# A selective-scan block on eight cores: the fourth of each four states meets C on GpSimd, softplus in three ScalarE passes, row sums from the evictions

### Which function is being tuned?

```python
xn = _layernorm(x)                                        # x: (8, 4096, 1024)
x  = x + attn(xn) + ffn(xn)

def attn(x):
    x_s, z, B_s, C_s, dt = split(x @ W_in.T)              # 2048, 2048, 16, 16, 64
    x_s = silu(causal_conv4(x_s) + conv_b)
    dt  = softplus(dt @ W_dt.T + b_dt)
    A   = -exp(A_log)                                     # (2048, 16)
    # scan over tokens, for every channel d and state n:
    #   h = exp(dt * A) * h + dt * B * x_s ;  y = sum_n h * C
    y   = (scan(...) + x_s * D) * silu(z)
    out = x + y @ W_out.T
    return layernorm(out) * ln_g + ln_b

def ffn(x):
    return (x @ CB.T) * (SCB / 127) + bias
```

### What was edited?

Of each four states the first three go on as before. The fourth ("kept") is not transposed: GpSimd multiplies `hb` in place with C, which has been written to memory as rows and read back to all 128 partitions (`Cbc`), and TensorE adds the product to `pY` with the identity. Softplus is made from Exp, GpSimd's minimum, Ln, plus a Relu of the argument less 40. The row sum of the output norm is taken from the accumulators of the two evictions, so that ScalarE's second pass over `rr` goes. On GpSimd the row statistics of the output norm move behind the sum and product of dt.

```diff
-NH = 4
+NT = 12
+NH = 3
+        def kept(n):
+            return n % 4 == 3
+        def hb_of(g):
+            return (0, 4)[g // 4 % 2] if kept(g % NS) else 1 + g % 4
...
-        hb = sb("hb", [128, NH, T], BF16)
-        hT = [sb("hT_" + c, [128, NTB, 128], BF16) for c in "abcd"]
+        hb = sb("hb", [128, 5, T], BF16)
+        hT = [sb("hT_" + c, [128, NTB, 128], BF16) for c in "abc"]
...
SyncE
+            def cbc_load(w, k):
+                sync.wait_ge(qCS, 16 * NTB * (w + 1))
+                if w >= 1:
+                    sync.wait_ge(gH, 4 * (NJ * w - 1) + k + 1)
+                src = h_C[w, k:k + 1, :].to_broadcast([128, T])
+                sync.dma_start(out=Cbc[:, k, :], in_=src).then_inc(qCB, 16)
...
-                    if s >= 0:
+                    if s >= 0 and not kept(n):
                         turn_h(16 * s + n)
...
TensorE
+            def do_y_kept(b):
+                tensor.wait_ge(gH, b + 1)
+                for h in range(2):
+                    hs = slice(h * 512, (h + 1) * 512)
+                    ins = tensor.matmul(pYt[:, hs], identb[:], hb[:, hb_of(4 * b + 3), hs], start=False, stop=(b % 4 == 3))
+                ins.then_inc(pYK, 1)
...
-                    if 0 <= 16 * s + n - LAG:
+                    if 0 <= 16 * s + n - LAG and not kept((n - LAG) % NS):
                         do_y(16 * s + n - LAG)
+                    if s >= 0 and n in (8, 13):
+                        do_y_kept(4 * s + (n - 8) // 5)
+                    if s >= 1 and n in (1, 2):
+                        do_y_kept(4 * s - 3 + n)
...
ScalarE
                             scalar.activation(out=ff[:, 0:512], in_=(M0, M1)[n], func=AF.Identity, scale=st1[:, qp // 2, 2:3],
-                                              bias=st1[:, qp // 2, 1:2]).then_inc((aOA, aOB)[n], 1)
+                                              bias=st1[:, qp // 2, 1:2],
+                                              accum_out=st2[:, 6 + qp % 2:7 + qp % 2]).then_inc((aOA, aOB)[n], 1)
                     if n == 4 and s >= 1:
-                        scalar.wait_ge(pY, 16 * s)
+                        scalar.wait_ge(pY, NT * s)
+                        scalar.wait_ge(pYK, 4 * s)
...
-                        scalar.activation(out=ysb[:], in_=pM[:], func=AF.Abs, bias=bdt[:, pj:pj + 1]).then_inc(aV, 1)
+                        scalar.activation(out=ysb[:], in_=pM[:], func=AF.Exp, bias=bdt[:, pj:pj + 1]).then_inc(aV, 1)
...
-                        scalar.activation(out=dtu[:], in_=pM[:], func=AF.Relu, bias=bdt[:, pj:pj + 1]).then_inc(aFR, 1)
+                        scalar.activation(out=dtu[:], in_=pM[:], func=AF.Relu, bias=bdt40[:, pj:pj + 1]).then_inc(aFR, 1)
                     if n == 9 and more:
-                        scalar.wait_ge(aV, 2 * p + 1)
-                        scalar.activation(out=ysb[:], in_=ysb[:], func=AF.Exp, scale=-1.0).then_inc(aV, 1)
-                        scalar.wait_ge(aV, 2 * p + 2)
+                        scalar.wait_ge(gMN, p + 1)
                         scalar.activation(out=dt[p % 2][:], in_=ysb[:], func=AF.Ln, bias=cns[:, 2:3]).then_inc(aDT, 1)
...
-                        stats(rr[:], st2, nst).then_inc(aS2, 1)
-                        nst += 1
+                        scalar.activation(out=xn[:], in_=rr[:], func=AF.Square, accum_out=st2[:, 1:2]).then_inc(aS2, 1)
...
GpSimd
+            def times_C(b):
+                s, k = divmod(b, 4)
+                gpsimd.wait_ge(vS, 4 * b + 4)
...
+                h = hb[:, hb_of(4 * b + 3), :]
+                gpsimd.tensor_tensor(out=h, in0=h, in1=Cbc[:, k, :], op=ALU.mult).then_inc(gH, 1)
...
+                if s >= 1:
+                    times_C(4 * s - 1)
...
-                if j == 0 and 1 <= s < NSTEP:
-                    build(w, 14, 20)
...
+                if 0 <= s < NSTEP:
+                    times_C(4 * s)
+                if j == 0 and 1 <= s < NSTEP:
+                    build(w, 14, 20)
                 if turn:
                     build(w + 1, 3, 6)
-                if t2 is not None:
-                    gpsimd.wait_ge(aS2, t2 + 1)
-                    row_stats(st2, gT2)
-                    seq += 1
                 if more:
+                    gpsimd.wait_ge(aV, p + 1)
+                    gpsimd.tensor_scalar(out=ysb[:], in0=ysb[:], scalar1=math.exp(40.0), scalar2=None, op0=ALU.min).then_inc(gMN, 1)
                     gpsimd.wait_ge(aDT, p + 1)
...
                     gpsimd.tensor_tensor(out=dtu[:], in0=dt[p % 2][:], in1=ut[:], op=ALU.mult).then_inc(gDTU, 1)
+                if 0 <= s < NSTEP:
+                    times_C(4 * s + 1)
+                if t2 is not None:
+                    gpsimd.wait_ge(aS2, t2 + 1)
...
+                    row_stats(st2, gT2)
...
+                if 0 <= s < NSTEP:
+                    times_C(4 * s + 2)
```

More of the change, by code:

```diff
@@ L66, in sb @@
             return ent(nc.sbuf_tensor(name, shape, dtype))
-        pX, pY, pXS, pCV, pDT, pLN, pZ, pOU, pT = [sem(n) for n in (
-            "pX", "pY", "pXS", "pCV", "pDT", "pLN", "pZ", "pOU", "pT")]
+        pX, pY, pYK, pXS, pCV, pDT, pLN, pZ, pOU, pT = [sem(n) for n in (
+            "pX", "pY", "pYK", "pXS", "pCV", "pDT", "pLN", "pZ", "pOU", "pT")]
         aC, aE, aXS, aU, aDT, aZ, aYS, aOA, aOB, aST, aRS, aSM, aS2, aR2, aSQ, aV, aFR = [sem(n) for n in (
@@ L74, in build_nc @@
             "vC", "vS", "vK", "vTI", "vXN", "vBD", "vR", "vT2", "vO")]
-        gK, gHU, gDT, gDTU, gYG, gBD, gTI, gXN, gR, gT2, gO, gSEQ, gXB, gFF, gLN, gDD, gCD = [sem(n) for n in (
-            "gK", "gHU", "gDT", "gDTU", "gYG", "gBD", "gTI", "gXN", "gR", "gT2", "gO", "gSEQ", "gXB", "gFF", "gLN", "gDD", "gCD")]
+        gK, gHU, gDT, gDTU, gYG, gBD, gTI, gXN, gR, gT2, gO, gSEQ, gXB, gFF, gLN, gDD, gCD, gH, gMN = [sem(n) for n in (
+            "gK", "gHU", "gDT", "gDTU", "gYG", "gBD", "gTI", "gXN", "gR", "gT2", "gO", "gSEQ", "gXB", "gFF", "gLN", "gDD", "gCD", "gH", "gMN")]
         qC, qCW, qWS, qXW, qXL, qLN, qWx, qWz = [sem(n) for n in (
@@ L180, in later_phase, with t_count, carry_of @@
             return ("x", s + 2) if s + 2 < NSTEP else (None, None)
+        def kept(n):
+            return n % 4 == 3
+        def t_count(g):
+            s, n = divmod(g, NS)
+            return NT * s + 3 * (n // 4) + n % 4
+        def hb_of(g):
+            return (0, 4)[g // 4 % 2] if kept(g % NS) else 1 + g % 4
+        def carry_of(g):
+            j, n = g // NS % NJ, g % NS
+            return j * NS + n // 4 * 4 + hb_of(g) - n // 4 % 2
         NOQ = (NW - 1) * NJ
@@ L186, in tok, with h_C_of @@
             return slice(i * 128, (i + 1) * 128)
+        def h_C_of(i):
+            return h_C[i // NTB][:, tok(i % NTB)]
         def xin_of(i):
@@ L280, in _ @@
                 sync.dma_start(out=h_xnT[:, :, tok(i)], in_=xnT[:, :, tok(i)]).then_inc(qXS[0], 16)
+                if i >= 1:
+                    sync.wait_ge(aSM, i)
+                    sync.dma_start(out=h_C_of(i - 1), in_=Cev).then_inc(qCS, 16)
+            sync.wait_ge(aSM, NTB)
+            sync.dma_start(out=h_C_of(NTB - 1), in_=Cev).then_inc(qCS, 16)
+            def cbc_load(w, k):
[4 more added lines that the diff above has]
+                sync.dma_start(out=Cbc[:, k, :], in_=src).then_inc(qCB, 16)
             def wo_load(l):
@@ L294, in turn_h @@
             def turn_h(g):
+                tc = t_count(g)
                 sync.wait_ge(vS, g + 1)
[L297 to L299 removed]
+                if tc >= NH:
+                    sync.wait_ge(pY, tc - NH + 1)
+                sync.dma_start_transpose(out=hT[tc % NH][:], in_=hb[:, hb_of(g), :]).then_inc(qH[tc % NH], 16)
             def wx_keep(p):
@@ L322, in wz_load @@
                     sync.dma_start(out=wz[:], in_=h_Wz[p % NJ].rearrange("p (k c) -> p k c", c=128)).then_inc(qWzl, 16)
+            for k in range(4):
+                cbc_load(0, k)
             for s in range(-1, NSTEP):
@@ L340, in _ @@
                 for n in range(NS):
-                    if s >= 0:
+                    if s >= 0 and not kept(n):
                         turn_h(16 * s + n)
+                    if s >= 0 and j == NJ - 1 and w + 1 < NW and n in (10, 14):
+                        cbc_load(w + 1, (n - 10) // 4)
+                    if s >= 1 and j == 0 and n in (2, 6):
+                        cbc_load(w, 2 + (n - 2) // 4)
                     if q is not None and q % 2 == 0 and n in (13, 15):
@@ L349, in _ @@
                         wo_load((n - 5) // 2)
-                    if q is not None and q % 2 == 0 and n == (7 if j == 0 else 1):
+                    if q is not None and q % 2 == 0 and n == (10 if j == 0 else 1):
                         t = q // 2
@@ L396, in _ @@
                         sync.dma_start(out=xnT[:], in_=h_xnT[:, :, (w + 1) * T:(w + 2) * T]).then_inc(qXW, 16)
-                    if n == 14 and ts is not None:
+                    if n == 13 and ts is not None:
                         sync.wait_ge(aSM, ts + 1)
```

(68 more changed lines are left out.)

43 lines of the change are left out of this document (29 added, 14 removed).

### Where does the old version spend its time?

The page is one execution under the profiler, slowest core; times in us unless marked ns, Lnnn a source line. Parts: engine busy times, 40 slices in busy tenths (PEclk is TensorE's granted clock), DMA queues, the critical chain, the costliest instruction groups (busy, mean ns, idle before and its releaser), DMA issues.

```text
span 3185.4 us, 64076 instructions; the slowest of 8 cores (3139.9 to 3185.4 us)
## 1 busy us (share of the span) xinstructions
PE 2287.1 (72%) x21376; PEld 1571.9 (49%) x21376; DVE 2452.0 (77%) x1337; ACT 2244.6 (70%) x2594; POOL 1313.7 (41%) x1176
## 2 busy tenths in 40 slices
PE   2666667767577777777757887877757877778768
PEld 1444445545455555555435555555545555555534
DVE  3777777788687888887757888878767878788756
ACT  4666677668577778887657777877757777678732
POOL 0622322222753443434573344444494444443332
PEclk9877888888788999999878899889888899999879
DMA  6689989997999999999959999999868999998894
GB/s 136 110 155 150 154 156 156 143 144 141 174 175 183 175 182 183 183 199 187 191 109 174 203 200 179 193 187 187 187 128 173 185 173 181 172 169 176 167 203 126
DMA packets 1380896, 537.28 MB, mean 169 GB/s; under 512 B 1319072, under 2 KB 1319328, under 8 KB 1380384
## 3 DMA queue, kind: packets, MB, share of 16 engines
q1 hardware_dynamic: 1358080, 457.08, 78.1%
q0 software_dynamic: 22496, 76.10, 10.5%
HBM read 203.55 MB, written 57.41 MB: 82 GB/s over the span
## 4 chain that ended last, share of the span: by engine, by line
ACT 25%; issue 18%; PE 16%; DMA 15%; DVE 12%; POOL 8%; SPq 5%; ACTq 1%; DVEq 0%; POOLq 0%
DVE hb L848 11%; DMA hT_c<-hb 6%; PE pM_t L485 6%; PE pY_t L478 3%; ACT dA_a L729 3%; ACT L729 3%; ACT dA_c L729 3%; ACT dA_b L729 3%; SPq L299 3%; POOL CD L937 3%; ACT L692 2%; DMA hT_d<-hb 2%; ACT L683 2%; DMA hT_b<-hb 2%; DMA hT_a<-hb 2%
## 5 line engine op out<-in xcount | busy, mean ns | idle before, releaser
L848 DVE TENSOR_TENSOR_SCAN hb<-dA_a,carry,pX_b 128x1024 bf16<-128x1024 f32 x128 | 298.6, 2333 | 93.8 <-ACT dA_a L729 71.6
L848 DVE TENSOR_TENSOR_SCAN hb<-dA_c,carry,pX_b 128x1024 bf16<-128x1024 f32 x128 | 298.6, 2333 | 85.1 <-ACT dA_c L729 66.0
L485 PE MATMUL pM_t<-xnT,wx 128*128 128x512 bf16 x1024 | 314.6, 451 | 67.9 <-ACT dtu L767 41.2
L848 DVE TENSOR_TENSOR_SCAN hb<-dA_b,carry,pX_b 128x1024 bf16<-128x1024 f32 x128 | 298.6, 2333 | 77.9 <-ACT dA_b L729 66.0
L848 DVE TENSOR_TENSOR_SCAN hb<-dA_a,carry,pX_a 128x1024 bf16<-128x1024 f32 x128 | 299.1, 2337 | 61.9 <-DMA hT_c<-hb 29.0
L848 DVE TENSOR_TENSOR_SCAN hb<-dA_b,carry,pX_a 128x1024 bf16<-128x1024 f32 x128 | 299.1, 2337 | 59.0 <-DMA hT_c<-hb 25.4
L848 DVE TENSOR_TENSOR_SCAN hb<-dA_c,carry,pX_a 128x1024 bf16<-128x1024 f32 x128 | 299.1, 2337 | 53.7 <-DMA hT_c<-hb 29.0
L485 PE MATMUL pM_t<-xnT,wz 128*128 128x512 bf16 x1024 | 285.4, 416 | 9.8 <-ACT ff L744 9.8
L459 PE MATMUL pX_b<-BD,dtuT_a 128*128 128x128 bf16 x2048 | 169.8, 230 | 136.3 <-DVE hb L848 136.3
L729 ACT ACTIVATE dA_b<-dt_b,A_neg 128x1024 f32<-128x1024 bf16 x171 | 195.9, 1146 | 99.2 <-DVE hb L848 98.8
L459 PE MATMUL pX_b<-BD,dtuT_b 128*128 128x128 bf16 x2048 | 174.2, 234 | 124.0 <-DVE hb L848 124.0
(11 more groups left out here) (198 smaller groups left out, 5834.2 us busy)
## 6 DMA issues: line engine op xcount, KB each, us to landing
ygt<-h_yg SPq DMA_DIRECT2D x28, 512.0 KB, 5.2
xres<-x POOLq DMA_DIRECT2D x28, 512.0 KB, 8.4
wo_a<-h_WoU SPq DMA_DIRECT2D x25, 512.0 KB, 4.8
wo_b<-h_WoU SPq DMA_DIRECT2D x25, 512.0 KB, 4.8
wo_c<-h_WoU SPq DMA_DIRECT2D x25, 512.0 KB, 4.8
wo_d<-h_WoU SPq DMA_DIRECT2D x25, 512.0 KB, 5.0
wo_e<-h_WoU SPq DMA_DIRECT2D x25, 512.0 KB, 4.9
wo_f<-h_WoU SPq DMA_DIRECT2D x25, 512.0 KB, 5.2
```

The lines of the kernel that those rows point to most:

```text
L485: ins = tensor.matmul((M0, M1)[h], wt[:, k, :], xnT[:, k, h * 512:(h + 1) * 512], start=(k == 0), stop=(k == NK - 1))
L848: vector.tensor_tensor_scan(out=hb[:, g % NH, :], data0=dA[g % 3][:], data1=pXt[g % 2][:], initial=first, op0=ALU.mult, op1=ALU.add).then_ ...
```

### How long did it take before?

| | |
|---|---|
| time, median of 3 (us) | 3189.87 (3187.74 to 3211.04) |
| profiled execution: its time / its span (us) | 3186.96 / 3185.4 |
| TensorE busy | 2287.1 us (72%) |
| VectorE busy | 2452.0 us (77%) |
| ScalarE busy | 2244.6 us (70%) |
| GpSimd busy | 1313.7 us (41%) |
| DMA, hardware queue (transposes and SyncE's loads), share of 16 engines' span | 78.1% |
| DMA, software queue (GpSimd's), share | 10.5% |
| mean DMA share from 1000 to 1600 us and from 1600 to 2200 us | 0.97, 0.93 |
| the chain that ended last, by engine | ACT 25%, issue 18%, PE 16%, DMA 15%, DVE 12%, POOL 8% |
| one scan (DVE `hb`) | 2.26 to 2.35 us, 1024 of them |
| VectorE idle before a scan until `hT_a`, `hT_b` or `hT_d` had landed | 47.1 + 37.5 + 30.5 us |
| VectorE idle before a scan until `pX` was made | 85.4 + 15.1 us |
| ScalarE idle before its copy of `pY` to `ysb` | 220.0 us, 64 copies |

### What happened to the run time?

Change in run time: -0.61%.

The changed kernel takes 3172.87 us (median of 17 executions; the kernel before 3187.46 us beside them). The ratio is 0.9939, with a 95% interval of 0.9916 to 0.9962: faster by 0.6%, where 4% was forecast. In some executions the cores of one half of the chip run at a lower granted clock (0.80 against 0.88 in the longest one) and the time is longer; the medians count these executions, the ratios leave out those that were clearly longer by it. The profiled execution's slowest core has a span of 3156.0 us.

A forecast was written before the change was run, and what follows sets the result against it. The prediction took VectorE's 1024 scans, busy 2452 us, to set the pace, with only its idle time to win. Sum: 3190 - 100 - 45 - 10 + 25 = 3060 us, range 2965 to 3150.

The forecast's parts named there:

- fewer transposes: VectorE's 201 us of waits for transposes: removing 256 of 1024 state transposes wins back half, 100 us.
- ScalarE's saved passes: On ScalarE, one pass fewer in 64 steps and in 24 output tiles, 92 us; half counted, 45 us won.
- SyncE's list: In output-tile steps the sum of dt no longer waits behind row statistics, freeing SyncE's in-order list sooner: 10 us won.
- the changes of window: GpSimd's list already full with diagonals at three changes, plus the first window's round trip of C: together 25 us lost.
- the ScalarE term: Gain expected from relieving ScalarE: 45 us for its saved passes and 10 us for SyncE's in-order list.
- its wait hidden: GpSimd's minimum between Exp and Ln, 1.2 us a step, is hidden while ScalarE makes a dA.
- The rival that was named: GpSimd's late fourth-state product holds TensorE: 2 us per step eats the gain, 4 us gives 3315 us; slower 0.08.

### Why was the prediction wrong?

The forecast was 3060 us: 100 us won by fewer transposes, 45 us by ScalarE's saved passes, 10 us by SyncE's list, and 25 us lost at the changes of window. The kernel took 3172.87 us, a ratio of 0.9939.

**The main cause.** The new path of the fourth state alone (GpSimd's product with C in place of the transpose, softplus and row sums as before) gave a ratio of 0.9735 (0.9681 to 0.9789), a gain of 2.65% or 84 us. The two parts that were to relieve ScalarE then took back 2.0%, 65 us, instead of adding 55 us. The step that failed is the ScalarE term (45 us for the saved passes, 10 us for SyncE's list), in its sign: each of the two parts saved a pass and put in its place a wait of ScalarE for GpSimd, which holds everything behind it in ScalarE's list. The profiled execution of the whole change is 50 us longer than that of the new path alone: 29 us at the changes of window, by the minimum, and 36 us in the odd steps of the two middle windows (those in which an output tile is finished), by the moved row statistics, less 10 us in the odd steps of the last window. The softplus with GpSimd's minimum, added alone to the new path, gave 0.9854; the row sums with the row statistics moved gave 0.9907; both together 0.9939. The losses do not simply add up.

**The minimum.** The forecast took 1.2 us for it, from an add and multiply on the same shape, and called its wait hidden. It took 2.77 us. In an undisturbed even step the kernel before does this on ScalarE (start us, us, engine, line, operation):

```profile
1872.79 1.05 ACT L770 ACTIVATE ysb<-ysb 128x1024 f32<-128x1024 f32 x1
1873.93 1.15 ACT L772 ACTIVATE dt_a<-ysb,cns 128x1024 bf16<-128x1024 f32 x1
```

and the changed one, in the same step, on GpSimd and ScalarE:

```profile
1871.09 2.77 POOL L1133 TENSOR_SCALAR ysb<-ysb 128x1024 f32<-128x1024 f32 x1 [1.72 <-ACT ysb L841]
...
1873.95 1.15 ACT L847 ACTIVATE dt_a<-ysb,cns 128x1024 bf16<-128x1024 f32 x1 [0.99 <-POOL ysb L1133]
```

The Ln starts where it started before, in both kernels 17 us after the step's copy of pY (at 1856.85 and 1856.93 us): 1.05 us of work became 0.99 us of waiting. In such a step the saved pass is worth nothing; the loss comes at the changes of window. There GpSimd still has diagonals for the next window to build ahead of the minimum, as the timeline of the changed kernel shows:

```profile
807.17 1.11 ACT L841 ACTIVATE ysb<-pM_t,bdt 128x1024 f32<-128x1024 f32 x1 [0.69 <-POOL sz_a L1116]
...
810.91 3.77 POOL L1009 TENSOR_TENSOR BD<-identb,CB_b 128x1024 bf16<-128x1024 bf16 x2
814.65 1.90 POOL L1017 TENSOR_TENSOR CD<-identb,CB_b 128x1024 bf16<-128x1024 bf16 x1
816.52 1.90 POOL L1009 TENSOR_TENSOR BD<-identb,CB_b 128x1024 bf16<-128x1024 bf16 x1
818.39 1.90 POOL L1017 TENSOR_TENSOR CD<-identb,CB_b 128x1024 bf16<-128x1024 bf16 x1
820.28 2.76 POOL L1133 TENSOR_SCALAR ysb<-ysb 128x1024 f32<-128x1024 f32 x1
823.14 1.15 ACT L847 ACTIVATE dt_a<-ysb,cns 128x1024 bf16<-128x1024 f32 x1 [12.81 <-POOL ysb L1133]
```

The Exp that feeds the minimum began at 807.17 us; the minimum began 13 us later, and the Ln waited 12.81 us at the head of ScalarE's list with every dA behind it. With the new path alone the six steps around the changes took 340.7 us, of which VectorE waited 36 us for dA and 116 us in all before its scans; the softplus with the minimum added to it made 368.7 us, with 80 us and 145 us (my sums of its waits). The same kernel in three passes without the minimum took 344.6 us there, and its ratio was 0.9762 against 0.9854. The Trainium skill, page "Perfetto Trace Analysis", section "Tensor Engine Instruction (MATMUL, LD_WEIGHTS)", calls the execution queues of ScalarE, VectorE and GpSimd strict FIFO; the 12.81 us, in which ScalarE did nothing else, agree.

**The saved pass.** Three passes without the minimum, on the new path, gave 0.9762 (0.9714 to 0.9809), against 0.9735 for four. The forecast counted half of each saved pass. In the profiled executions VectorE's waits for dA fell only from 254 to 241 us, while ScalarE's wait for the next projection (its copies to xs) rose from 39 to 69 us: ScalarE comes earlier to the next thing that it must wait for. Beside the moved row sums, three passes without the minimum gave 0.9818 and four passes 0.9907, on two different chips; so the pass is worth between nothing and some 28 us, and the half that was counted for it is neither shown nor excluded.

**The moved row statistics.** The forecast saw that SyncE waits for the product of dt behind them and expected to win 10 us. That wait nearly went. In SyncE's waits, the kernel before and then the changed one:

```profile
SPq L384 <- POOL dtu L1043: 106.0, 27, 12.1
```

```profile
SPq L432 <- POOL dtu L1138: 10.4, 1, 10.4
```

What the forecast missed is who else waits for the statistics. With them moved, ScalarE's Ln of the output norm waits 44.4 us for them in the whole change, against 3.9 us before; behind it in ScalarE's list stand the evictions that TensorE needs. One odd step of the kernel with the new path and the moved row sums (four passes, no minimum) shows the chain:

```profile
1158.60 2.13 POOL L1136 TENSOR_TENSOR dt_b<-dt_b,dtu 128x1024 bf16<-128x1024 bf16 x1 [11.19 <-ACT dt_b L849]
...
1160.88 2.13 POOL L1138 TENSOR_TENSOR dtu<-dt_b,ut 128x1024 bf16<-128x1024 bf16 x1
...
1162.96 2.12 POOL L1039 TENSOR_TENSOR hb<-hb,Cbc 128x1024 bf16<-128x1024 bf16 x1
...
1165.07 0.34 POOL L1144 TENSOR_SCALAR st<-st,cns 128x1 f32<-128x1 f32 x1
...
1166.27 0.34 POOL L1046 TENSOR_SCALAR st<-st 128x1 f32<-128x1 f32 x1 [0.17 <-POOL st L1043]
...
1166.71 0.39 ACT L716 ACTIVATE st<-st,cns 128x1 f32<-128x1 f32 x1 [2.02 <-POOL st L1046]
...
1168.64 0.17 ACT L738 CAST CB_a<-pM_t 128x28 bf16<-128x28 f32 x1
...
1169.06 1.02 PE L580 MATMUL pM_t<-wo_e,ygt 128*128 128x512 bf16 x4 [1.96 <-ACT CB_a L738]
...
1171.65 2.35 DVE L929 TENSOR_TENSOR_SCAN hb<-dA_a,carry,pX_a 128x1024 bf16<-128x1024 f32 x1 [1.97 <-PE pX_a L511]
...
1174.38 0.60 POOL L1169 DMA_DIRECT2D out<-rr  x1 [0.56 <-POOL rr L1167]
1174.62 1.31 SPq L341 DMA_TRANSPOSE hT_c<-hb  x1
1174.99 0.53 POOL L1181 DMA_DIRECT2D xres<-x  x1
...
1187.40 2.35 DVE L929 TENSOR_TENSOR_SCAN hb<-dA_b,carry,pX_a 128x1024 bf16<-128x1024 f32 x1 [5.57 <-DMA hT_c<-hb]
```

Three operations of 2.1 us now stand ahead of the statistics: the sum and the product of dt, and also the kept state's next product with C, which the diff puts there too. A place behind the first two alone was not run. A wait of 2.02 us on ScalarE becomes 1.96 us on TensorE and 1.97 us on VectorE. The transpose of that delayed scan is now issued 0.24 us behind the store of finished output rows (512 KB) and just ahead of the next load of 512 KB. The chain of waits of this run gives it 12.69 us to land, where the median landing of hT_c is 3.5 us. Then VectorE waits 5.57 us. With the statistics in their old place, in the same step, the same operations stand so:

```profile
1147.69 0.37 ACT L716 ACTIVATE st<-st,cns 128x1 f32<-128x1 f32 x1
...
1156.23 1.97 SPq L341 DMA_TRANSPOSE hT_c<-hb  x1
...
1158.61 0.61 POOL L1169 DMA_DIRECT2D out<-rr  x1 [0.56 <-POOL rr L1167]
1159.22 0.53 POOL L1181 DMA_DIRECT2D xres<-x  x1
```

ScalarE does not wait, and the transpose leaves 2.4 us ahead of the store. That step took 42.7 us against 52.8 us. The other middle odd steps are alike, though the transpose often leaves just ahead of the store instead of behind it. In 12 of the 14 (all but the two right ahead of a change of window) the moved place has one transpose within 0.6 us of the store, and it lands after 6.9 to 12.7 us; the old place has one 1.5 to 2.5 us ahead, which lands after 3.6 to 4.9 us, and the first one behind lands after 5.1 to 7.9 us (my readings of the two traces). With this one difference the ratio was 0.9793 against 0.9907. In the middle odd steps VectorE's waits for transposes were 23 against 46 us, and those for pX 20 against 41 us (my sums), which is 44 of the 53 us by which these steps differ in sum.

**The transposes.** That fewer transposes shorten VectorE's waits was right: the waits for transposes fell from 201 to 74 us with the new path alone and to 86 us in the whole change. But the waits for pX rose from 100.5 to 161.7 us with the new path alone, most of it at the changes of window (38 to 78 us), where TensorE stood waiting for the product. The price was not split rightly. Transposes put back as mere traffic, in a kernel without the product, cost 1.1%, some 36 us (4 to 68 us by the ends of the two intervals), not 100 us. What else makes up the new path's 84 us was not measured apart; that nobody waits any more for those 256 transposes to land may be part of it. So it is in part luck that 84 us are close to the 75 us forecast for this part, 100 less 25.

**The rival that was named.** It was that GpSimd comes late with the product and holds TensorE; TensorE did wait 41.9 us for it, 36 us of them at the changes of window. With the product left out the whole change stood at 0.9856 against 0.9939. That 0.8% lies at the changes of window, where TensorE waited for the product for 8 to 15 us at a time: the six steps there took 336.2 us without the product and 369.3 us with it. So the rival was partly right: there the crowded GpSimd holds TensorE by the product and ScalarE by the minimum. Either stall alone made the six steps 336 to 346 us, about the 342.4 us of the kernel before, which had stalls of its own there (ScalarE waited 36 us for GpSimd's product of y with the gate, in three places); both together made 369 us. In the other steps the product held nothing that showed.

**The changes of window.** 25 us were forecast there and at the start of the first window, and 27 us were found at the changes, but for another reason, so the match is luck. On the slowest cores the new path alone loses nothing there (340.7 us against 342.4 us); as a mean over the eight cores it loses 8 us (343.5 us against 335.0 us). The rest, up to 369.3 us in either count, comes with the minimum on top of the product.

### What carries over to other kernels?

Before a step is handed to another engine and back, compare the wait that it puts into the first engine's list with the pass that it saves, at the moment when the second engine is busiest: here a pass of 1.05 us became 0.99 us of waiting in a quiet step and 12.81 us in a crowded one. Before an operation is moved back in an engine's list, look up every engine that waits for it, small ones too: four operations on 128x1 tiles, none above 0.35 us, came late and, in the step shown, held ScalarE, TensorE and VectorE for 2 us each, and that was enough to put a transpose beside a 512 KB store. When a change has several parts that touch one chain, run them one by one: here one part alone was faster by 2.65%, the whole only by 0.6%.

### What did the runs show of the hardware?

GpSimd's minimum with a constant on 128x1024 f32 took 2.77 us. On the same shape an add and multiply with two per-partition scalars took 1.20 us, and a multiply and add with two constants 1.08 us (one operation on `scb`). So neither the shape nor the constant makes the price; whether it is the minimum itself, or that it had no second operation beside it, no run separates. The Trainium skill, page "GPSIMD Engine Reference", section "3.1 Elementwise — side-by-side cycle accounting", gives 769 ns for 512 elements at its best rate; an estimate from it for 1024 elements is 1.54 us, and none of the three measured times is that.

A DMA transpose of 256 KB within SBUF landed after 6.9 to 12.7 us in the 12 steps in which it was issued within 0.6 us of a 512 KB store, where the median of all transposes was 3.3 to 3.5 us in the same run (new path with the moved row sums).

VectorE's scans did not slow down beside a GpSimd that was busy 64% instead of 41% of the span: 2.31 to 2.35 us with the carry in both kernels.
